# Operands of the second attention in another order: lines before q and k, pieces spread over sixteen heads, TensorE's piece before the values

**Profile.** The page is one execution under the profiler, slowest core; times in us unless marked ns, Lnnn a source line. Parts: engine busy times, 40 slices in busy tenths (PEclk is TensorE's granted clock), DMA queues, the critical chain, the costliest instruction groups (busy, mean ns, idle before and its releaser), DMA issues.

```text
span 1026.1 us, 25492 instructions
## 1 busy us (share of the span) xinstructions
PE 857.4 (84%) x9999; PEld 532.0 (52%) x9999; DVE 741.1 (72%) x1794; ACT 656.5 (64%) x1154; POOL 407.4 (40%) x667
## 2 busy tenths in 40 slices
PE   4688888877376798989989899898898869898987
PEld 2344455545254465666656566565565534444434
DVE  4776888898886777677686867768688456656653
ACT  4668888747144465766666576766566738585865
POOL 3043555456557455384654637355032210101000
PEclk9899999989686699999999999999999989899999
DMA  5000000000333362533425244352532000000000
GB/s 150 22 0 1 1 1 1 1 1 2 106 88 98 78 171 58 133 103 95 127 68 160 62 116 127 76 155 63 150 107 66 2 1 1 21 2 21 1 22 21
DMA packets 70698, 63.60 MB, mean 62 GB/s; under 512 B 30600, under 2 KB 62824, under 8 KB 70576
## 3 DMA queue, kind: packets, MB, share of 16 engines
q1 hardware_dynamic: 70064, 61.90, 23.0%
q10 hardware_dynamic: 512, 0.02, 0.0%
HBM read 34.02 MB, written 27.36 MB: 60 GB/s over the span
## 4 chain that ended last, share of the span: by engine, by line
PE 37%; POOL 10%; DVE 9%; issue 6%; ACT 5%; SPq 1%; DMA 1%; POOLq 0%; DVEq 0%; ACTq 0%
PE bank L2115 12%; PE bank L1693 6%; PE bank L1668 2%; PE bank L1649 2%; PE bank L1641 2%; PE bank L1630 2%; POOL M L1434 2%; ACT 4g L2173 1%; POOL M L1435 1%; DVE bank L1777 1%; DVE 4f L2209 1%; PE bank L1623 1%; PE bank L1633 1%; POOL sq L1451 1%; PE bank L1659 1%
## 5 line engine op out<-in xcount | busy, mean ns | idle before, releaser
L1857 ACT ACTIVATE ET<-bank 64x512 f32<-64x512 f32 x128 | 75.5, 590 | 100.0 <-PE bank L1659 99.2
L2196 DVE TENSOR_TENSOR act<-4f,act 128x512 f16<-128x512 f32 x96 | 66.4, 691 | 57.7 <-ACT act L2163 57.5
L1852 ACT ACTIVATE ET<-bank 128x768 f32<-128x768 f32 x128 | 103.2, 806 | 2.4
L1777 DVE TENSOR_TENSOR bank<-bank,W 128x256 f32<-128x256 f32 x128 | 54.7, 427 | 52.7 <-PE bank L1623 52.7
L1693 PE MATMUL bank<-ET,vv 128*32 128x128 f32 (+2 forms) x1792 | 89.1, 323 | 0.8 <-DVE O L1812 0.8
L1787 DVE TENSOR_REDUCE mo<-bank 128x4 f32<-128x512 f32 x128 | 87.4, 683 | 2.4 <-PE bank L1633 2.3
L1782 DVE TENSOR_TENSOR bank<-bank,WT 128x256 f32<-128x256 f32 x128 | 55.1, 431 | 44.2 <-PE bank L1649 41.1
L2163 ACT ACTIVATE act<-4f 128x512 f16<-128x512 f32 x96 | 60.4, 630 | 28.3 <-DVE 4f L2209 26.2
L1795 DVE TENSOR_REDUCE mo<-bank 128x3 f32<-128x384 f32 x128 | 70.0, 547 | 0.0
L1796 DVE TENSOR_REDUCE mo<-bank 128x3 f32<-128x384 f32 x128 | 70.0, 547 | 0.0
L2115 PE MATMUL bank<-act,std 128*128 128x512 f16 x256 | 58.3, 390 | 0.0
(11 more groups left out here) (384 smaller groups left out, 2544.8 us busy)
## 6 DMA issues: line engine op xcount, KB each, us to landing
ring<-scr_q SPq DMA_DIRECT2D x16, 324.0 KB
QO<-scr_q SPq DMA_DIRECT2D x16, 324.0 KB
ring<-scr_a SPq DMA_DIRECT2D x16, 252.0 KB
KA<-scr_a SPq DMA_DIRECT2D x16, 252.0 KB
ring<-scr_k SPq DMA_DIRECT2D x16, 168.0 KB
KB<-scr_k SPq DMA_DIRECT2D x16, 168.0 KB
scr_a<-dk SPq DMA_DIRECT2D x8, 288.0 KB, 2.6
X<-in_x SPq DMA_DIRECT2D x8, 256.0 KB, 5.1
```

The source lines that it names most:

```text
L1777: dve.tensor_tensor(half(psD, 1), half(psD, 1), over(W[:, h * HB:(h + 1) * HB], NT), ALU.mult).then_inc(s_wq, 1)
L1852: act.activation(ET[n % NE][:, T:SEG * P], psXT[:, 0:NP * P], ACT.Exp).then_inc(s_expo, 1)
L1857: act.activation(to[0:HB, :], psDT[0:HB, :], ACT.Exp)
L2196: dve.tensor_tensor(lo, f32_[f % 3], hi, ALU.subtract).then_inc(s_lo, 1)
```

**Old kernel.**

- time, median of 3 (lowest to highest): 1028.92 us (1028.7 to 1029.7)
- the profiled execution: its own time, its span: 1027.37 us, 1026.1 us
- PE busy: 857.4 us (84%), 9999 instructions
- DVE busy: 741.1 us (72%)
- ACT busy: 656.5 us (64%)
- POOL busy: 407.4 us (40%)
- mean granted clock of PE: 0.939 of full speed
- loop of the second attention, first to last DVE weighting by query (L1777): 321.4 to 794.7 us

**Reference program.**

```python
h = _layernorm(x, axis=-1) * (1 + ca) + sa
qkv = (x @ w_qkv.T + b_qkv).reshape(B, T, 3, H, dh)          # here x is h
std_logits = jnp.einsum('bhqd,bhkd->bhqk', q, k) * scale
write_lines = exterior(x_prev @ w1_write.T, x @ w2_write.T)   # 6 numbers a head, of length 1
read_lines = exterior(x @ w1_read.T, x @ w2_read.T)
incidence = jnp.einsum('bqhp,bkhp->bhqk', read_lines, J_write)
weights = decays[:, None, None] ** diffs_pos[None] * past[None].astype(x.dtype)
bias = incidence * weights[None] * bias_scale[None, :, None, None]
attn = jax.nn.softmax(jnp.where(causal_mask[None, None], -jnp.inf, std_logits + bias), axis=-1)
out = jnp.einsum('bhqk,bkhd->bqhd', attn, v).reshape(B, T, D)
return out @ w_out.T + b_out
```

**Change tried.** The pieces of a batch stand in another order. The lines (L1271, L1272) come right after the transposed layer norm, then the values, and q and k after them. DVE's statistics of the next batch are taken inside the present batch's pieces, from the third batch on; POOL's inverse root likewise. DVE's scaled and low parts are cut in four pieces in place of three. POOL's splitting of q and k stands behind its work on the lines. Two scratch tiles (dq32, and dqn32 with dkn32) lie in M in place of cp. SP stores the lines in two halves and stores q and k of a batch one batch later in the code. PE's piece stands in front of the products with the values, and the rows of a batch leave two steps earlier. POOL adds the bias to x in the seventh step of a batch in place of the first, and DVE takes the largest low part of a weight of the last stage one step later.

```diff
@@ -958,7 +958,7 @@
     BEGIN, FREE = 147, 159
-    LINES = 12
+    LINES = 8
...
@@ -985,6 +985,9 @@
             dve.wait_ge(second.s_add, (n + ahead.slots) // H + 1)
+        if n == H + 4 - ahead.slots:
+
+            dve.wait_ge(second.s_add, 3)
         if n is not None:
...
@@ -1088,8 +1091,8 @@
     x32 = [M[:, i * T:(i + 1) * T] for i in range(2)]
-    dk32, dq32 = sq[0:NR, 0:KX], cp[0:NR, 0:T]
-    dqn32, dkn32 = cp[0:NR, T:T + NT * HB], cp[0:NR, T + NT * HB:T + 2 * NT * HB]
+    dk32, dq32 = sq[0:NR, 0:KX], M[0:NR, 2 * T:3 * T]
+    dqn32, dkn32 = M[0:NR, 0:NT * HB], M[0:NR, NT * HB:2 * NT * HB]
     wo, bqk = sb("3wo", D), sb("3bqk", 2)
...
@@ -1142,7 +1145,7 @@
-        return H * b + 31
+        return H * b + 29
...
@@ -1184,18 +1187,19 @@
-    def keep_lines(b):
+    def keep_lines(b, j):
+
         p = b % 2
-        sp.wait_ge(s_dlo, 2 * b + 2)
-        sp.wait_ge(s_rawlo, 2 * b + 2)
-        for n, r0, x, first_twice in (("a", 3 * DH, rows_of(dk, 2), False), ("k", R_STD, rows_of(raw, 4)[:, 2:4], False),
-                                      ("q", R_STD, rows_of(dq, 2), True), ("q", R_DEC, rows_of(raw, 4)[:, 0:2], True)):
+        sp.wait_ge(s_dlo, 2 * b + j + 1)
+        sp.wait_ge(s_rawlo, 2 * b + j + 1)
+        for n, r0, x, first_twice in ((("a", 3 * DH, rows_of(dk, 2), False), ("k", R_STD, rows_of(raw, 4)[:, 2:4], False)),
+                                      (("q", R_STD, rows_of(dq, 2), True), ("q", R_DEC, rows_of(raw, 4)[:, 0:2], True)))[j]:
             two, one = (r0 + NL, r0) if first_twice else (r0, r0 + 2 * NL)
...
             sp.dma_start(blocks(n, p, one, one + NL), x[:, 0, :]).then_inc(s_wline, 16)
-        for n, x, z, parts in (("k", dkn, 0, (0, 1, 0)), ("q", dqn, 1, (0, 0, 1))):
-            for i, hilo in enumerate(parts):
-                sp.dma_start(half(blocks(n, p, NL * i, NL * (i + 1)), z), tiles(part(x, hilo, T // 2))).then_inc(s_wline, 16)
+        n, x, z, parts = (("k", dkn, 0, (0, 1, 0)), ("q", dqn, 1, (0, 0, 1)))[j]
+        for i, hilo in enumerate(parts):
+            sp.dma_start(half(blocks(n, p, NL * i, NL * (i + 1)), z), tiles(part(x, hilo, T // 2))).then_inc(s_wline, 16)
...
@@ -1235,14 +1239,15 @@
         keep_std(0)
-        keep_lines(0)
+        keep_lines(0, 0)
+        keep_lines(0, 1)
         fetch(0)
         fetch(1)
-        keep_std(1)
...
-        yield from blank(4)
+
+        yield from blank(3)
         pe.wait_ge(s_xh, b + 1)
...
@@ -1250,20 +1255,9 @@
         yield
-        pe.wait_ge(s_hT, b + 1)
-        pe.matmul(psA, wqkv[:, 0:D], hT[:, 1:T + 1], start=True, stop=True).then_inc(s_qkmm, 1)
-        yield
-        pe.wait_ge(s_x32, 2 * b + 1)
-        pe.matmul(psA, wqkv[:, D:2 * D], hT[:, 1:T + 1], start=True, stop=True).then_inc(s_qkmm, 1)
-        yield
-        pe.wait_ge(s_x32, 2 * b + 2)
-        for i in range(NT):
-            m = pe.matmul(psA[:, i * P:(i + 1) * P], hnow(i), wqkv[:, 2 * D:3 * D], start=True, stop=True)
-        m.then_inc(s_vmm, 1)
-        yield
         for s in range(2):
             if s == 0:
-                pe.wait_ge(s_vv, b + 1)
+                pe.wait_ge(s_hT, b + 1)
             else:
...
@@ -1272,26 +1266,36 @@
             yield
-        yield from blank(6)
+        pe.wait_ge(s_cp, 2 * b + 2)
+        for i in range(NT):
+            m = pe.matmul(psA[:, i * P:(i + 1) * P], hnow(i), wqkv[:, 2 * D:3 * D], start=True, stop=True)
+        m.then_inc(s_vmm, 1)
+        yield from blank(4)
+        pe.wait_ge(s_vv, b + 1)
+        if b >= 3:
+            pe.wait_ge(s_Y, b - 2)
+        pe.matmul(psA, wqkv[:, 0:D], hT[:, 1:T + 1], start=True, stop=True).then_inc(s_qkmm, 1)
+        yield
+        pe.wait_ge(s_x32, 2 * b + 1)
+        pe.matmul(psA, wqkv[:, D:2 * D], hT[:, 1:T + 1], start=True, stop=True).then_inc(s_qkmm, 1)
+        yield from blank(3)
         for j in range(2):
...
                 pe.wait_ge(s_Ln, b + 1)
-                pe.wait_ge(s_cp, 2 * b + 2)
-                if b >= 3:
-
-                    pe.wait_ge(s_Y, b - 2)
+                pe.wait_ge(s_x32, 2 * b + 2)
             else:
...
             m.then_inc(s_LT, 1)
-            yield from blank(2)
-
-    def operands_dve(b):
+            yield from blank(3)
+
+    def statistics(b):
         for i in range(NT):
...
         v.then_inc(s_stats, 1)
-        yield
+
+    def aggregates(b):
         dve.wait_ge(s_stats, b + 1)
...
@@ -1301,7 +1305,22 @@
         dve.tensor_scalar(ve, tiles(mv)[:, :, 1], EPS, None, ALU.add).then_inc(s_ve, 1)
-        yield from blank(12)
+
+    def operands_dve(b):
+
+        own, next_ = b < 2, 2 <= b + 1 < B
+        if own:
+            statistics(b)
+        yield
+        if own:
+            aggregates(b)
+        yield from blank(3)
+        if next_:
+            statistics(b + 1)
+        yield
+        if next_:
+            aggregates(b + 1)
+        yield from blank(5)
         if b == 0:
...
@@ -1315,67 +1334,71 @@
             yield
-        yield
-        for j in range(2):
-            ps, hi, lo = psA[0:NR, :], part(raw, 2 - 2 * j), part(raw, 3 - 2 * j)
-            dve.wait_ge(s_raw, 2 * b + j + 1)
-            if j == 0:
-                if b:
-                    dve.wait_ge(s_dlo, 2 * b)
-                for a in range(1, NT):
-                    dve.tensor_tensor(dk32[:, off[a]:off[a + 1]], ps[:, 0:P * a], Dk[:, KX // 2 - P * a:], ALU.mult)
-                yield
-                v = dve.tensor_tensor(tiles(dkn32), half(ps, 0), over(Dk[:, KX // 2 - HB:], NT), ALU.mult)
-            else:
-                dve.tensor_tensor(tiles(dq32), tiles(ps), over(Dq, NT), ALU.mult)
-                v = dve.tensor_tensor(tiles(dqn32), half(ps, 1), over(Dq[:, 0:HB], NT), ALU.mult)
-            v.then_inc(s_dec32, 1)
-            if j:
-                yield
-            dve.tensor_tensor(lo, ps, hi, ALU.subtract).then_inc(s_rawlo, 1)
+        yield from blank(2)
+        dve.wait_ge(s_raw, 2 * b + 1)
+        if b:
+            dve.wait_ge(s_dlo, 2 * b)
+        ps = psA[0:NR, :]
+        for a in range(1, NT):
+            dve.tensor_tensor(dk32[:, off[a]:off[a + 1]], ps[:, 0:P * a], Dk[:, KX // 2 - P * a:], ALU.mult)
+        yield from blank(2)
+
+        dve.wait_ge(s_std, 2 * b + 2)
+        dve.tensor_tensor(tiles(dkn32), half(ps, 0), over(Dk[:, KX // 2 - HB:], NT), ALU.mult).then_inc(s_dec32, 1)
+        dve.tensor_tensor(part(raw, 3), ps, part(raw, 2), ALU.subtract).then_inc(s_rawlo, 1)
+        yield
+        dve.wait_ge(s_raw, 2 * b + 2)
+        dve.tensor_tensor(tiles(dq32), tiles(ps), over(Dq, NT), ALU.mult)
+        yield
+        dve.tensor_tensor(tiles(dqn32), half(ps, 1), over(Dq[:, 0:HB], NT), ALU.mult).then_inc(s_dec32, 1)
+        dve.tensor_tensor(part(raw, 1), ps, part(raw, 0), ALU.subtract).then_inc(s_rawlo, 1)
+        yield
+
+    def operands_act(b):
+        for s in range(3):
+            if s == 2 if b < 2 else s < 2:
+                if s != 1:
+                    act.wait_ge(s_shift, b + 1)
+                    if b:
+                        act.wait_ge(s_xT, b)
+                for i in range(NT) if b < 2 else (2 * s, 2 * s + 1):
+                    a_ = act.activation(xh[:, i * D:(i + 1) * D], sh.x(b)[:, i * D:(i + 1) * D], ACT.Identity, bias=shift[:, i:i + 1], scale=rstd[:, i:i + 1])
+                if s:
+                    a_.then_inc(s_xh, 1)
             yield
-
-    def operands_act(b):
-        yield from blank(3)
-        act.wait_ge(s_shift, b + 1)
-        if b:
-            act.wait_ge(s_xT, b)
-        for i in range(NT):
-            a_ = act.activation(xh[:, i * D:(i + 1) * D], sh.x(b)[:, i * D:(i + 1) * D], ACT.Identity, bias=shift[:, i:i + 1], scale=rstd[:, i:i + 1])
-        a_.then_inc(s_xh, 1)
-        yield
         act.wait_ge(s_xT, b + 1)
         if b:
-            act.wait_ge(s_line, 2 * b)
+            act.wait_ge(s_qkmm, 2 * b)
         act.activation(hT[:, 1:T + 1], psA, ACT.Identity, bias=sh.chan["sa1"][:, b:b + 1], scale=sh.chan["ca1"][:, b:b + 1]).then_inc(s_hT, 1)
         yield
-        for j in range(2):
-            act.wait_ge(s_qkmm, 2 * b + j + 1)
-            if j == 0 and b:
-                act.wait_ge(s_L, b)
-            act.activation(x32[j], psA, ACT.Identity, bias=bqk[:, j:j + 1], scale=SCALE if j == 0 else 1.0).then_inc(s_x32, 1)
+        for s in range(2):
+            act.wait_ge(s_line, 2 * b + s + 1)
+            if s == 0 and b:
+                act.wait_ge(s_mult, 2 * b)
+            act.activation(part(cp, s), psA, ACT.Copy).then_inc(s_cp, 1)
             yield
...
                        psA.rearrange("p (i h e) -> p i h e", i=NT, h=H), ACT.Copy).then_inc(s_vv, 1)
-        yield
-        for s in range(2):
-            act.wait_ge(s_line, 2 * b + s + 1)
-            if s == 0 and b:
-                act.wait_ge(s_mult, 2 * b)
-                act.wait_ge(s_dlo, 2 * b)
-            act.activation(part(cp, s), psA, ACT.Copy).then_inc(s_cp, 1)
+        yield from blank(4)
+        for j in range(2):
```

(61 more changed lines are left out.)

**After the run.** Change in run time: -2.3%.

The changed kernel takes 1006.72 us (median of 5 runs, 1001.47 to 1008.48), the kernel before 1029.1 us (1028.7 to 1029.77) beside it: a ratio of 0.977, 95% interval 0.9752 to 0.9787. The medians lie 22.4 us apart. The profiled execution is the fastest of the five, 1001.47 us with a span of 1000.2 us, so the two spans differ by 25.9 us, 3.5 more than the medians; that much is spread from run to run.

What follows compares the result with a forecast made beforehand. PE was taken to set the pace in the loop wherever DVE or POOL do not hold it up. Winning 2.8 of 5.0 us idle per sixteen steps, over six batches, gave 17 us: likeliest 1012 us, range 999 to 1025 us.

Steps and rivals of the forecast that it cites:

- PE's idle time: Loop over the heads: 5.0 us of each sixteen steps of 61.4 us, all that a better order can win.
- steps where DVE's operand piece does not fit: Steps at 459.5 and 463.3 us: scaled keys (1.08 us) beside next statistics (0.78 us); PE idles 1.40 and 0.85 us.
- a wait of DVE for POOL: Step at 509.4 us: DVE waits for POOL's sum of squares, costing PE another 1.1 us.
- 2.8 us per sixteen steps: Loop over the heads: 2.8 of PE's 5.0 us idle time taken as won; some idle time stays.
- PE's 56.4 us stay: Loop over the heads: the change drops no work, so PE's busy time per sixteen steps stays at 56.4 us.
- cut smaller: DVE's pieces in the loop: the change was said to cut DVE's rest in pieces of about 1.1 us.
- PE's earlier piece: PE's piece in the loop: lets ACT start sooner, which is off the path; no gain was given for it.
- The sum: Whole kernel: six batches pass these places inside the loop, 6 x 2.8 = 17 us won; likeliest time 1012 us.
- Work beside the first layer: Work beside the first layer, only shifted by the change: put at zero.
- The strongest way to the other side: POOL's unit-length lines late for PE once a batch: 3.8 us wait, net 1.0 us lost, 1035 us; slower: chance 0.09.

**Why the prediction was right, and where its terms were off.**

**What bounds the loop.** The prediction took PE's idle time, 5.0 us of each sixteen steps of 61.4 us, as all that a better order can win, and put it down to steps where DVE's operand piece does not fit and to a wait of DVE for POOL. That held: the main cause of the gain is that PE hardly waits for DVE any more in the full steps. Between 400 and 700 us PE waited 24.9 us for DVE's weighting by query in the kernel before and 4.5 us in the changed one. For the statistics the cause is shown both ways. Putting the next batch's statistics (1.5 us of DVE) back beside the scaled keys made that step 1.46 us longer, 5.67 against 4.21 us, and the kernel 1016.79 us in place of 1006.72. Moving the statistics alone, in the kernel before, took sixteen steps from 61.4 to 60.06 us, 1.33 of the 2.87 us, and the kernel to 1022.74 us beside 1028.01. The Trainium skill's page "Perfetto Trace Analysis", in "Optimization Strategies", says to work on the engine that the matmul engine waits for; these two runs agree. The other half rests on the traces: DVE's wait for POOL's sum, 1.2 us a batch, and its waits for ACT's copies of the lines, 1.5 us a batch, are both gone, and no run splits their worth.

**How much of it.** It took 2.8 us per sixteen steps as won; measured 2.87 (61.40 to 58.53). The 2.8 was a choice between nothing and 5.0, and that it came so near is in part luck, for the way there was not as told: "PE's 56.4 us stay" was wrong. PE's idle time fell by 4.0 us and its busy time rose by 1.1. With PE's operand piece put back behind the logits by key the busy time was 56.44 us again, and with the piece put in front alone, in the kernel before, it was 57.41, so the rise belongs to PE's new place. The idle times that it quoted, 1.40, 0.85 and 1.1 us, were those of equal slices; in whole steps PE idled 0.94 us in the step with the scaled keys (5.34 us long), 0.84 us in the next, and 0.61 us where DVE waited for POOL's sum. DVE's scaled and low parts were not cut smaller, as it has it: they lie in four pieces of at most 1.1 us in both kernels, joined otherwise and in other steps.

**PE's earlier piece.** It was called off the path, since it only lets ACT start sooner. It is on the path in two ways that nearly cancel. DVE had waited 0.76 us for ACT's copy of the lines in each of two steps a batch, and with PE's piece in front this wait is gone; but PE's piece now delays the logits by key, for which DVE waits (1.71 us in one of the two steps in which PE makes the lines, 0.52 with the piece behind). With the piece put back, sixteen steps take 58.08 us in place of 58.53. Put in front alone, in the kernel before, it left sixteen steps at 61.52 us. So this part of the change costs about 0.45 us per sixteen steps; the whole times (1004.22 and 1006.72 us) do not settle it.

**The sum.** Six batches at 2.8 us gave 17 us; 22.4 us were measured between the medians, 25.9 us between the profiled spans. The term that was mis-sized is the number of batches. Only six have the next batch's statistics beside their scaled keys, but seven (all but the first) pass the scaled keys inside the loop, and 7 x 2.8 is 19.6 us. In the profiled pair the first 102 steps, which hold these seven places, brought 19.7 us: 5.7 in the first 22 steps, with two of them, and 14.0 in the eighty behind. Of the 5.7 us, 3.2 came back with the statistics beside the scaled keys again (76.01 against 72.85 us); the rest was not separated.

Near the loop's end, steps 110 to 118 brought 6.6 us that the prediction did not have. There PE had waited 2.8 us for the last batch's first fetch, which stood behind 14 stores in SP's queue, and had then worked at a granted clock of 0.50. In the changed kernel the stores are issued in two groups, and earlier, and the fetch is issued 6.9 us ahead of the step that needs it. Storing the lines all together again gave 3.5 of the 6.6 us back. The cause of the rest was not separated.

**Work beside the first layer.** It was put at zero; it costs about 3 us. From the fourth addition of the first layer's second part to the loop's first step the kernel before and the three built on its order take 104.3 to 104.4 us, the changed kernel 107.4 us and the three built on it 107.2 to 110.2 us, the most with PE's piece put back. Which piece does it was not tried. This miss and the 6.6 us have opposite signs, so the nearness of the whole sum owes something to luck too.

**The strongest way to the other side.** It named POOL's lines at unit length coming too late for PE, with the time at 1035 us. The changed kernel has no such wait between 400 and 700 us, but the mechanism is real: with POOL's sum taken one step later and the rest as before, PE waited 2.6 us a batch for POOL's normalised lines, and the kernel took 1040.7 us beside 1028.01.

**What to carry to other kernels.**

Read the length of each step, not the mean. DVE was busy for 75% of sixteen steps, and yet PE waited for it in the full ones; 1.5 us of DVE's work moved from a full step to light ones brought 1.3 us a batch.

Before one link of a chain is moved, look at what the later links have left. Relieving one wait by a step (DVE's for POOL) pushed the wait on to PE, and cost 12.7 us.

Where a fetch follows stores in one issuing queue, its start is late by their issue time, here 9.7 us for 14 stores, and by the wait for the last of them to land, here 1.5 us.

**What the runs showed of the hardware.**

A gap in PE's work can have a second price. After a wait of 1.8 us (statistics back beside the scaled keys) the granted clock fell to 0.50, the lower of the two levels (1.2 of 2.4 GHz), within two microseconds of PE's return and stayed there for about 3 us. After the same gap in another batch it stayed at 1.00. Single microseconds of that kernel:

```profile
515.00:516.00 1.00, 0.00 (x0) 0.00 (x0) 0.97 (x8) 0.62 (x1) 0.29 (x1) 1.00 0.30 102
516.00:517.00 1.00, 0.98 (x14) 0.72 (x14) 0.97 (x3) 0.00 (x0) 0.92 (x2) 1.00 0.96 293
517.00:518.00 1.00, 1.00 (x19) 0.58 (x19) 1.00 (x4) 0.00 (x0) 0.65 (x4) 0.78 0.88 199
518.00:519.00 1.00, 1.00 (x20) 0.72 (x19) 0.97 (x5) 0.00 (x0) 0.86 (x4) 0.50 0.68 133
519.00:520.00 1.00, 1.00 (x15) 0.80 (x16) 0.82 (x2) 0.97 (x2) 0.84 (x1) 0.50 0.23 68
```

The fall came after PE had begun to work again, not in the gap. It made sixteen steps 1.0 us longer (60.6 to 60.7 against 59.6 us), about as much as the pile itself. The Trainium skill's page "TensorE: Matmul & The Clock Gate", in "Part 1: The HAM clock gate", says that the clock is gated by how busy PE has been of late. That fits the three batches in which the clock fell; why it held in the fourth, after the same gap, these rows do not show.

PE's busy time in a profile is not a constant of the work. The same matmuls show 56.4 us of busy time per sixteen steps with PE's operand piece behind the logits by key and 57.5 us with it in front. The kernel before and the one with the piece put back have the first figure; the changed kernel and the kernel before with the piece in front (57.41 us) have the second.
